# Turning matmuls from 32-bit exponentials, and a softmax over two halves of the keys, in an attention kernel with mixed heads

## The chip, the cores and the metric

The kernel runs on one core of a Trainium2 chip. A core has TensorE (PE; PEld is its loading of weights), VectorE (DVE), ScalarE (ACT), GpSimd (POOL) and SyncE (SP), which only issues transfers here. The metric is the device time of one execution in microseconds; a smaller one is better.

## The reference

Input is x of (4, 2048, 256). A layer of attention with 16 heads of 16 is followed by a soft mixture of 16 experts; each is added to its input and normalised. The part that the change touches is the attention, where the heads are mixed before and after the softmax:

```python
logits = jnp.einsum('bhid,bhjd->bhij', q, k) * SCALE
logits = jnp.einsum('bhij,gh->bgij', logits, Wpre)
attn = jax.nn.softmax(logits, axis=-1)
attn = jnp.einsum('bhij,gh->bgij', attn, Wpost)
out = jnp.einsum('bhij,bhjd->bhid', attn, v)
```

The softmax runs over the 2048 keys j. Everything is float32.

## The kernel before

Each batch element (4 of them) is worked off in three stages: the projections to K, Q and V, a long loop over tiles, and the mixture's experts over all rows. The loop is nearly all of the time. A tile is 8 queries x 16 mixed heads, 128 rows, against all 2048 keys; a batch element has 256 tiles (16 groups `it` of 16 slots `t`), 1024 in all. In slot T each engine runs a list written out by hand in its `slot`, for tile T and for the tiles one and two before it; the engines meet through counting semaphores.

For one tile:

- GpSimd mixes Q with `Wpre` into `at` and splits it into the float16 parts `AH` and `AL` (L431, L439, L444), seven slots ahead.
- TensorE makes the scores in four chunks `c` of 512 keys: `scores`, six float16 matmuls each (L1177), into `psS`. `psS` has five banks, so that chunk 0 has one for even and one for odd tiles.
- VectorE takes the maximum of each chunk (`chunk_max`, L794), the largest of the four (`row_bound`, L798) and scales it to the shift `nmax` (L805).
- ScalarE takes the exponentials with that shift into `pr`, float32, in three instructions of 512, 1024 and 512 keys with their sums (`exps`, L596).
- ScalarE casts `pr` to float16, `ph` (`highs`, L619). The rest `pr - ph` goes to `pl`: 1536 keys on VectorE (`low`, L845), 512 on GpSimd (L501).
- VectorE adds the sums and inverts them (L830, L837). The post-mixing weights `rt` times this inverse are made as `rp` on GpSimd (L509), as float16 `rh` on ScalarE (L626), and their rest `rl` on GpSimd (L517).
- TensorE turns the tile: `turn` mixes the heads and brings the keys onto the partitions, two slots later, in two halves `hf` of 8 key blocks. The exponentials are the stationary operand, 64 rows x 128 keys, the weights `r` the moving one of 64 columns; `ih` selects one of two row groups of 64 rows, each with its own bank of `psP` (L1197). Three products, `ph*rh`, `ph*rl` and `pl*rh`, are added up.
- ScalarE writes the float16 upper part of `psP` into `big` (`mixed_high`, L607), VectorE the rest (`mixed_low`, L814). `psP` has one buffer: a half waits until VectorE has read out the one before it.
- Every eight tiles TensorE multiplies V with the result into `psO`, in four pieces (`output`, L1212). Once in sixteen slots the rows' own work goes along: `y` (L1223), two transposes (L1231, L1245), the logits of the experts (L1238). It uses `psM`, which is the same bank as `psO`.

TensorE's slot in order is: score chunks 0 and 1 of tile T, first half of `turn` for T-2, output pieces 0 and 1 where there are any, chunk 2, piece 2, chunk 3, second half of `turn`, piece 3, `y`.

In the stage of the experts L1329 multiplies float32 weights of 64 columns with 16 moving ones; its matmuls go to two column groups.

Of the kernel before, what the change touches and what calls it, by code (L numbers as in the profile page):

```python
# [51 lines left out]
LC = 3  # L52
NL = LC * CW
# [18 lines left out]
EXPS = ((1, 2), (2, 4), (0, 1))  # L72
NE = len(EXPS)
# [9 lines left out]
def seq_layer(nc, x, xT, wqk, wv, bqk, bv, wpre, wpost, imask, wout, bout, gamma, beta, mu, scale,  # L83
              w1, b1, w2, b2, cos_t, sin_t, ident_d, out):
    ctx = ExitStack()
    with ctx:
# [26 lines left out]
        rh = sb("rh", [P, 4, HP], F16)  # L113
        rl = sb("rl", [P, 4, HP], F16)
# [15 lines left out]
        mx = sb("mx", [P, 2, NC])  # L130
        top = sb("top", [P, 1])
        nmax = sb("nmax", [P, 2])
        sums = sb("sums", [P, 2, NE])
        tot = sb("tot", [P, 1])
        rec = sb("rec", [P, 2])
        rp = sb("rp", [P, HP])
# [68 lines left out]
        psS = ctx.enter_context(nc.psum_tensor("psS", [P, NC + 1, CW], F32))  # L205
# [3 lines left out]
        psM = psO  # L209

        def bank(t, c):

            return NC if c == 0 and t % 2 else c

# [20 lines left out]
        s_rs = sem("s_rs")  # L235
        s_rh = sem("s_rh")
        s_rp = sem("s_rp")
        s_rl = sem("s_rl")
        s_ph = sem("s_ph")
        s_pl = sem("s_pl")  # L240
        s_plg = sem("s_plg")
# [34 lines left out]
        FROM_ONE = [s_A, s_rs, s_rh, s_rl, s_pl, s_plg, s_D, s_F, s_y, s_mx, s_exp, s_ph,  # L276
# [117 lines left out]
        def _(g):  # L394
# [5 lines left out]
            with g.Fori(0, B) as b:  # L400
# [95 lines left out]
                def low(T, t, early):  # L496

                    g.wait_ge(s_ph, T * 3 + 3 + 1)
                    if not early:
                        g.wait_ge(s_D, (T - 1) * 2 + 1)  # L500
# [3 lines left out]
                def post(T, t):  # L504

                    g.wait_ge(s_rs, T * 2 + 2 + 1)
                    g.wait_ge(s_rl, T + 1)
# [3 lines left out]
                def post_low(T, t, early):  # L511

                    g.wait_ge(s_rp, T + 1)
                    g.wait_ge(s_rh, T + 1 + 1)
                    if not early:
                        g.wait_ge(s_D, (T - 3) * 2 + 1)
                    g.tensor_tensor(rl[:, t % 4, :], rp[:, :], rh[:, t % 4, :], ALU.subtract).then_inc(s_rl, 1)  # L517

                def slot(it, t, first, work, live=True):

                    T = (b * NIT + it) * TI + t
                    if live:
# [4 lines left out]
                    roots(t, work, 1)  # L527
                    if live:
                        mixq_low(it, t + LEAD)
                    roots(t, work, 2)  # L530
                    if work is not None and t == POOL_SLOT["bias"]:
                        add_bias(work)
                    if not (first and t < 1):
                        post(T - 1, (t - 1) % TI)
                        post_low(T - 1, (t - 1) % TI, first and t < 5)
                        low(T - 1, (t - 1) % TI, first and t < 3)
                    roots(t, work, 3)
# [16 lines left out]
                post((b * NIT + NIT) * TI - 1, TI - 1)  # L554
                post_low((b * NIT + NIT) * TI - 1, TI - 1, False)
                low((b * NIT + NIT) * TI - 1, TI - 1, False)
# [8 lines left out]
        def _(a):  # L565
            barrier(a, 1)
            with a.Fori(0, B) as b:
# [17 lines left out]
                def exps(T, t, n, early):  # L585

                    c0, c1 = EXPS[n]
                    cs = slice(c0 * CW, c1 * CW)
                    if n == 0:
                        a.wait_ge(s_mx, T * 6 + 6 + 1)  # L590
                        if not early:
                            a.wait_ge(s_rs, (T - 1) * 2 + 1)
                            a.wait_ge(s_pl, (T - 1) * 2 + 1)
                            a.wait_ge(s_plg, T - 1 + 1)
                    s0 = bank(t, c0)
                    a.activation(pr[:, t % 2, cs], psS[:, s0:s0 + c1 - c0, :].rearrange("p c n -> p (c n)"), ACT.Exp,  # L596
                                 bias=nmax[:, t % 2:t % 2 + 1], scale=SSCALE,
                                 accum_out=sums[:, t % 2, n:n + 1]).then_inc(s_exp, 1)
# [11 lines left out]

                def highs(T, t, part, early):

                    cs = (slice(0, N2), slice(N2, NL), slice(NL, N))[part]
                    halves = (1, 2, 2)[part]
                    if part == 0:
                        a.wait_ge(s_exp, T * NE + NE + 1)
                    if not early:
                        a.wait_ge(s_D, (T - 2) * 2 + halves + 1)
                    a.activation(ph[:, t % 2, cs], pr[:, t % 2, cs], ACT.Copy).then_inc(s_ph, 1)  # L619

                def post_high(T, t, early):

                    a.wait_ge(s_rs, T * 2 + 2 + 1)
                    if not early:
                        a.wait_ge(s_D, (T - 3) * 2 + 1)
                    a.activation(rh[:, t % 4, :], rt[:, :], ACT.Copy, scale=rec[:, t % 2:t % 2 + 1]).then_inc(s_rh, 1)  # L626
# [19 lines left out]
                def slot(it, t, first, work, live=True):  # L646
# [6 lines left out]
                    def mixed(d, c):  # L653
                        if not (first and t < d):
                            mixed_high(T - d, (t - d) % TI, c, G + (t - d) // TG)

                    mixed(2, 2)
                    if not (first and t < 1):
                        post_high(T - 1, (t - 1) % TI, first and t < 5)
                    if live:  # L660
                        exps(T, t, 0, early)
                    mixed(2, 3)
                    if live:
                        exps(T, t, 1, early)
                        exps(T, t, 2, early)
                    mixed(1, 0)
                    if work is not None and t == ACT_SLOT["turn_u"]:
                        turn(work)
                    mixed(1, 1)
                    if work is not None and t == ACT_SLOT["weigh"]:  # L670
                        weigh(work)
                    if live:
                        highs(T, t, 0, early)
                        highs(T, t, 1, early)
                        highs(T, t, 2, early)
# [10 lines left out]
                Tl = (b * NIT + NIT) * TI  # L686
                mixed_high(Tl - 1, TI - 1, 2, 0)
                mixed_high(Tl - 1, TI - 1, 3, 0)
# [19 lines left out]
        def _(v):  # L708
# [39 lines left out]
            with v.Fori(0, B) as b:  # L748
# [41 lines left out]
                def chunk_max(T, t, c, early):  # L790
                    v.wait_ge(s_S, T * NC + c + 1)
                    if c == 0 and not early:
                        v.wait_ge(s_mx, (T - 1) * 6 + 1)
                    v.tensor_reduce(mx[:, t % 2, c:c + 1], psS[:, bank(t, c), :], X, ALU.max).then_inc(s_mx, 1)  # L794

                def row_bound(T, t):
                    v.wait_ge(s_mx, T * 6 + 4 + 1)
                    v.tensor_reduce(top[:, 0:1], mx[:, t % 2, :], X, ALU.max).then_inc(s_mx, 1)  # L798

                def shift(T, t, early):  # L800

                    v.wait_ge(s_mx, T * 6 + 5 + 1)
                    if not early:
                        v.wait_ge(s_exp, (T - 1) * NE + 1)
                    v.tensor_scalar(nmax[:, t % 2:t % 2 + 1], top[:, 0:1], -SSCALE, LIFT * math.log(2.0),  # L805
                                    ALU.mult, ALU.add).then_inc(s_mx, 1)
# [21 lines left out]
                def total(T, t):  # L828
                    v.wait_ge(s_exp, T * NE + NE + 1)
                    v.tensor_reduce(tot[:, 0:1], sums[:, t % 2, :], X, ALU.add).then_inc(s_rs, 1)  # L830

                def recip(T, t, early):

                    v.wait_ge(s_rs, T * 2 + 1 + 1)
                    if not early:
                        v.wait_ge(s_rl, T - 2 + 1 + 1)
                    v.reciprocal(rec[:, t % 2:t % 2 + 1], tot[:, 0:1]).then_inc(s_rs, 1)  # L837

                def low(T, t, h, early):

                    cs = (slice(0, N2), slice(N2, NL))[h]
                    v.wait_ge(s_ph, T * 3 + h + 1 + 1)
                    if not early:
                        v.wait_ge(s_D, (T - 2) * 2 + h + 1 + 1)
                    v.tensor_tensor(pl[:, t % 2, cs], pr[:, t % 2, cs], ph[:, t % 2, cs], ALU.subtract)\  # L845
                        .then_inc(s_pl, 1)
# [163 lines left out]
                def slot(it, t, first, work, live=True):  # L1010
# [11 lines left out]
                    if one:  # L1022
                        total(T - 1, t_1)
# [380 lines left out]
```

## Time and profile before

| | |
|---|---|
| time, median of 3 runs | 9455.35 us (9444.43 to 9457.73) |
| the profiled execution | 9468.79 us, its span 9466.9 us |
| TensorE busy | 8530.5 us, 90% |
| VectorE busy | 8133.6 us, 86% |
| ScalarE busy | 7179.3 us, 76% |
| GpSimd busy | 5235.5 us, 55% |
| mean granted TensorE clock | 0.975 of full speed |

A share is an average over stages. Matmuls are pipelined, so their durations overlap and a busy time counts the tail of the last one. "Idle before" in a group is time in which the engine had nothing running ahead of an instruction of the group, with the name of what it then waited for.

### The profile page before, as it was taken

The page shows a single profiled execution, that of the slowest core. Times are in us where ns is not written, and L with a number is a line of the kernel's source. Part 1 is how long each engine was busy: PE and PEld are TensorE (multiplying, and loading weights), DVE is VectorE, ACT ScalarE, POOL GpSimd, SP SyncE. Part 2 cuts the span into 40 slices and gives each one's busy share as a digit, 9 for nine tenths or more (in the row PEclk, how much of TensorE's full clock was granted, in tenths as well). Part 3 has the DMA queues.
Part 4 walks back from the last instruction along what each step waited for, and adds up shares of the span by engine and source line. Part 5 has one row for each costly group of instructions (what it writes and reads, how often), then busy time and mean ns, then how long its engine had stood idle before and what let it go on. Part 6 is the DMA issues. An engine that isn't in the chain of part 4 may idle for free.

```text
span 9466.9 us, 411153 instructions
## 1 busy us (share of the span) xinstructions
PE 8530.5 (90%) x158060; PEld 4596.5 (49%) x158060; DVE 8133.6 (86%) x16365; ACT 7179.3 (76%) x14720; POOL 5235.5 (55%) x8933
## 2 busy tenths in 40 slices
PE   7999999997799999999779999999978999999996
PEld 3545454544454544454445454545444544544444
DVE  7888988896789898889679888888967988898886
ACT  5887888885588788888558888888845888888884
POOL 5555655553555565555255555555525555555552
PEclk9999999998899999999899999999989999999998
DMA  0000000001000000000100000000020000000002
GB/s 29 7 9 8 8 7 8 8 7 66 20 7 8 8 8 7 9 7 7 66 21 7 8 8 8 7 9 8 8 69 16 7 8 8 9 7 8 7 9 73
DMA packets 101109, 144.57 MB, mean 15 GB/s; under 512 B 8096, under 2 KB 90656, under 8 KB 96800
## 3 DMA queue, kind: packets, MB, share of 16 engines
q1 hardware_dynamic: 99104, 117.57, 3.7%
q8 instruction: 1290, 21.14, 0.9%
q14 instruction: 715, 5.86, 0.2%
HBM read 75.60 MB, written 41.94 MB: 12 GB/s over the span
## 4 chain that ended last, share of the span: by engine, by line
DVE 35%; PE 33%; issue 20%; ACT 7%; DVEq 2%; SPq 1%; DMA 1%; POOL 1%; ACTq 1%; POOLq 0%
PE psS L1177 16%; DVE mx L794 13%; DVE big L814 10%; PE psP L1197 7%; PE psO L1212 6%; DVE pl L845 5%; ACT pr L596 3%; ACT big L607 2%; PE psO L1223 1%; DVE top L798 1%; ACT rh L626 1%; PE psS L1316 1%; DVE rec L837 1%; PE psS L1151 1%; PE psS L1345 1%
## 5 line engine op out<-in xcount | busy, mean ns | idle before, releaser
L607 ACT ACTIVATE big<-psP 128x512 f16<-128x512 f32 x4096 | 2335.3, 595 | 1543.5 <-PE psP L1197 798.3
L814 DVE SCALAR_TENSOR_TENSOR big<-psP,big 128x512 f16<-128x512 f32 x4096 | 2650.0, 679 | 462.8 <-ACT big L607 459.4
L794 DVE TENSOR_REDUCE mx<-psS 128x1 f32<-128x512 f32 x4096 | 2718.4, 680 | 239.4 <-PE psS L1177 230.6
L1177 PE MATMUL psS<-KH,AH 128*128 128x512 f16 x8192 | 2478.0, 384 | 380.6 <-ACT pr L596 288.9
L596 ACT ACTIVATE pr<-psS,nmax 128x512 f32<-128x512 f32 (+1 forms) x3072 | 2527.7, 833 | 119.2 <-DVE nmax L805 104.5
L517 POOL TENSOR_TENSOR rl<-rp,rh 128x64 f16<-128x64 f32 x1024 | 811.7, 793 | 3115.3 <-issue 1823.7
L1177 PE MATMUL psS<-KH,AL 128*128 128x512 f16 x8192 | 2446.3, 380 | 0.0
L1177 PE MATMUL psS<-KL,AH 128*128 128x512 f16 x8192 | 2445.7, 380 | 0.0
L619 ACT ACTIVATE ph<-pr 128x512 f16<-128x512 f32 (+1 forms) x3072 | 2145.4, 772 | 0.1
L845 DVE TENSOR_TENSOR pl<-pr,ph 128x1024 f16<-128x1024 f32 (+1 forms) x2048 | 2003.9, 979 | 53.9 <-issue 26.0
L1197 PEld LDWEIGHTS psP<-rh,ph 64*128 64x128 f16 x32768 | 1433.7, 95 | 1106.8 <-DVE big L814 915.1
L1197 PE MATMUL psP<-rh,ph 64*128 64x64 f16 x32768 | 1679.5, 192 | 200.7 <-DVE big L814 167.3
L1197 PE MATMUL psP<-rl,ph 64*128 64x64 f16 x32768 | 1660.0, 190 | 0.0
L1197 PE MATMUL psP<-rh,pl 64*128 64x64 f16 x32768 | 1660.0, 190 | 0.0
L1197 PEld LDWEIGHTS psP<-rl,ph 64*128 64x128 f16 x32768 | 1462.7, 95 | 0.0
L1197 PEld LDWEIGHTS psP<-rh,pl 64*128 64x128 f16 x32768 | 1462.0, 95 | 0.0
L1177 PEld LDWEIGHTS psS<-KH,AL 128*128 128x128 f16 x8192 | 803.5, 98 | 977.1 <-issue 16.7
L1177 PEld LDWEIGHTS psS<-KL,AH 128*128 128x128 f16 x8192 | 803.8, 98 | 973.3 <-issue 11.6
L501 POOL TENSOR_TENSOR pl<-pr,ph 128x512 f16<-128x512 f32 x1024 | 1274.1, 1244 | 1.4 <-issue 1.4
L1177 PEld LDWEIGHTS psS<-KH,AH 128*128 128x128 f16 x8192 | 561.8, 98 | 1219.6 <-ACT pr L596 761.7
L431 POOL TENSOR_TENSOR at<-Q,wpre_q 128x128 f32<-128x128 f32 x2048 | 1105.5, 559 | 46.0 <-DVEq L295 20.5
L444 POOL TENSOR_TENSOR AL<-at,AH 128x256 f16<-128x256 f32 x1024 | 688.7, 673 | 63.9
(136 smaller groups left out, 6195.1 us busy)
## 6 DMA issues: line engine op xcount, KB each, us to landing
ph<-in_xT SPq DMA_DIRECT2D x16, 512.0 KB, 4.5
xr<-in_x SPq DMA_DIRECT2D x64, 128.0 KB, 2.1
d_x<-x SPq DMA_DIRECT2D x64, 128.0 KB, 1.7
d_xn<-xn SPq DMA_DIRECT2D x64, 128.0 KB, 1.7
d_lg<-lg SPq DMA_DIRECT2D x64, 128.0 KB, 1.7
d_ct<-cT SPq DMA_DIRECT2D x64, 128.0 KB, 2.1
Q<-in_w SPq DMA_DIRECT2D x8, 1024.0 KB, 12.0
out<-V SPq DMA_DIRECT2D x16, 512.0 KB, 3.3
```

Source lines behind the costliest of these rows:

```text
L431: g.tensor_tensor(v, Q[:, :, bass.ds(i0, HQ)].unsqueeze(2).broadcast_to([P, KT, H, HQ]), wpre_q[:, :].unsqueeze(1).unsqueeze(3).broadcast_ ...
L444: g.tensor_tensor(AL[:, t % TG, :, :], at[:, :, :], AH[:, t % TG, :, :], ALU.subtract).then_inc(s_A, 1)
L501: g.tensor_tensor(pl[:, t % 2, NL:N], pr[:, t % 2, NL:N], ph[:, t % 2, NL:N], ALU.subtract).then_inc(s_plg, 1)
L517: g.tensor_tensor(rl[:, t % 4, :], rp[:, :], rh[:, t % 4, :], ALU.subtract).then_inc(s_rl, 1)
L596: a.activation(pr[:, t % 2, cs], psS[:, s0:s0 + c1 - c0, :].rearrange("p c n -> p (c n)"), ACT.Exp, bias=nmax[:, t % 2:t % 2 + 1], scale=S ...
L607: a.activation(PT[:, hf * JH:(hf + 1) * JH, :, 0, i0:i0 + HQ], psP[:, ih, :].rearrange("p (j g i) -> p j g i", j=JH, g=H), ACT.Copy, scale ...
L619: a.activation(ph[:, t % 2, cs], pr[:, t % 2, cs], ACT.Copy).then_inc(s_ph, 1)
L794: v.tensor_reduce(mx[:, t % 2, c:c + 1], psS[:, bank(t, c), :], X, ALU.max).then_inc(s_mx, 1)
L814: v.scalar_tensor_tensor(out=PT[:, js, :, 1, i0:i0 + HQ], in0=psP[:, ih, :].rearrange("p (j g i) -> p j g i", j=JH, g=H), scalar=MDROP, in ...
L845: v.tensor_tensor(pl[:, t % 2, cs], pr[:, t % 2, cs], ph[:, t % 2, cs], ALU.subtract)\
L1177: mm = pe.matmul(psS[:, bank(t, c), :], A_[:, k8, k, :], K_[:, k, c * CW:(c + 1) * CW], start=n == 0, stop=n == 5)
L1197: mm = pe.matmul(psP[:, ih, j * HP:(j + 1) * HP], p_[rows, t % 2, cs], r_[rows, t % 4, :], start=n == 0, stop=n == 2, tile_position=(ih * ...
```

## The change

The exponentials go to TensorE as float32, without `ph` and `pl`, and so do the weights, without `rh` and `rl`: `turn` has one float32 product where three float16 ones stood. The softmax is taken over two halves of 1024 keys. The first half's exponentials use the first half's maximum, the second's the maximum over both; the factor between them, `f0`, enters the sum on GpSimd and the weights of the first half, so that `rp` now holds two sets of weights. ScalarE makes the shifts `nb` and the factor. The upper parts of tile T-2 are all taken in slot T. `psS` has four banks, and `psM` one of its own.

```diff
-        psS = ctx.enter_context(nc.psum_tensor("psS", [P, NC + 1, CW], F32))
+        psS = ctx.enter_context(nc.psum_tensor("psS", [P, NC, CW], F32))
-        psM = psO
+        psM = ctx.enter_context(nc.psum_tensor("psM", [P, CW], F32))
...
@@ GpSimd @@
-                    g.tensor_tensor(pl[:, t % 2, NL:N], pr[:, t % 2, NL:N], ph[:, t % 2, NL:N],
-                                    ALU.subtract).then_inc(s_plg, 1)
...
-                    g.tensor_scalar(rp[:, :], rt[:, :], rec[:, t % 2:t % 2 + 1], None, ALU.mult).then_inc(s_rp, 1)
...
-                    g.tensor_tensor(rl[:, t % 4, :], rp[:, :], rh[:, t % 4, :], ALU.subtract).then_inc(s_rl, 1)
+                    g.tensor_scalar(tot[:, p:p + 1], sums[:, p, 0:1], f0[:, p:p + 1], sums[:, p, 1:2],
+                                    ALU.mult, ALU.add).then_inc(s_tot, 1)
...
+                    g.tensor_tensor(rr[:, p, 0:1], rr[:, p, 1:2], f0[:, p:p + 1], ALU.mult).then_inc(s_r0, 1)
...
+                    g.tensor_tensor(rp[:, t % 4, :, :], rt[:, :].unsqueeze(1).broadcast_to([P, 2, HP]),
+                                    rr[:, t % 2, :].unsqueeze(2).broadcast_to([P, 2, HP]), ALU.mult).then_inc(s_rp, 1)
@@ ScalarE @@
+                def bound(T, t, h):
...
+                    a.wait_ge(s_mx, T * 3 + 2 * h + 1 + 1)
+                    a.activation(nb[:, p, h:h + 1], top[:, p, m:m + 1], ACT.Copy, bias=LIFT * math.log(2.0),
+                                 scale=-SSCALE).then_inc(s_nb, 1)
+                def exps(T, t, h, early):
...
+                    a.wait_ge(s_nb, T * 2 + h + 1 + 1)
...
+                    a.activation(pr[:, p, h * N2:(h + 1) * N2], psS[:, 2 * h:2 * h + 2, :].rearrange("p c n -> p (c n)"),
+                                 ACT.Exp, bias=nb[:, p, h:h + 1], scale=SSCALE,
+                                 accum_out=sums[:, p, h:h + 1]).then_inc(s_exp, 1)
+                def factor(T, t, early):
...
+                    a.activation(f0[:, p:p + 1], nb[:, p, 0:1], ACT.Exp, bias=nb[:, p, 1:2], scale=-1.0).then_inc(s_f, 1)
...
-                    a.activation(ph[:, t % 2, cs], pr[:, t % 2, cs], ACT.Copy).then_inc(s_ph, 1)
...
-                    a.activation(rh[:, t % 4, :], rt[:, :], ACT.Copy, scale=rec[:, t % 2:t % 2 + 1]).then_inc(s_rh, 1)
@@ VectorE @@
-                    v.tensor_reduce(mx[:, t % 2, c:c + 1], psS[:, bank(t, c), :], X, ALU.max).then_inc(s_mx, 1)
+                    v.wait_ge(s_S, T * NC + 2 * h + 2)
+                    v.tensor_reduce(top[:, t % 2, h:h + 1], psS[:, 2 * h:2 * h + 2, :].rearrange("p c n -> p (c n)"),
+                                    X, ALU.max).then_inc(s_mx, 1)
...
-                    v.tensor_tensor(pl[:, t % 2, cs], pr[:, t % 2, cs], ph[:, t % 2, cs], ALU.subtract)\
-                        .then_inc(s_pl, 1)
@@ TensorE @@
-                        last = (0, 1, 2, 2)[c]
-                        pe.wait_ge(s_exp, (T - 1) * NE + last + 1)
+                        pe.wait_ge(s_exp, (T - 1) * 2 + c // 2 + 1 + 1)
...
-                        for n, (p_, r_) in enumerate(((ph, rh), (ph, rl), (pl, rh))):
-                            for ih in range(2):
-                                rows = slice(ih * HP, (ih + 1) * HP)
-                                mm = pe.matmul(psP[:, ih, j * HP:(j + 1) * HP], p_[rows, t % 2, cs],
-                                               r_[rows, t % 4, :], start=n == 0, stop=n == 2,
-                                               tile_position=(ih * HP, 0))
+                        for ih in range(2):
+                            rows = slice(ih * HP, (ih + 1) * HP)
+                            mm = pe.matmul(psP[:, ih, j * HP:(j + 1) * HP], pr[rows, t % 2, cs],
+                                           rp[rows, t % 4, hf, :], start=True, stop=True,
+                                           tile_position=(ih * HP, 0))
```

## Rows read from the trace of the kernel before

**Rows 1.** The page: busy us, share of the span, instructions.
```profile
PE 8530.5 (90%) x158060; PEld 4596.5 (49%) x158060; DVE 8133.6 (86%) x16365; ACT 7179.3 (76%) x14720; POOL 5235.5 (55%) x8933
```
**Rows 2.** Busy time by stretch: stretch, its us, PE, PEld, DVE, ACT, POOL, clock, DMA, GB/s.
```profile
3000.00:3400.00 400.00, 374.09 (x7187) 199.24 (x7179) 354.33 (x718) 322.04 (x663) 231.44 (x405) 0.99 0.03 7
```
**Rows 3.** The same stretch, the turning matmuls of L1197 alone: PE, PEld, clock.
```profile
3000.00:3400.00 400.00, 81.57 (x4486) 70.44 (x4477) 0.99 0.03 7
```
**Rows 4.** Order in time, PE: start us, us, engine, line, operation, shapes, count.
```profile
3026.02 0.59 PE L1177 MATMUL psS<-KH,AH 128*128 128x512 f16 x2
...
3028.70 0.20 PE L1197 MATMUL psP<-rh,ph 64*128 64x64 f16 x2
...
3029.39 0.19 PE L1197 MATMUL psP<-rh,pl 64*128 64x64 f16 x2
3029.51 0.60 PE L1177 MATMUL psS<-KH,AH 128*128 128x512 f16 x2
```
**Rows 5.** Chain that ended last, 3000 to 3060 us: start us, us, what.
```profile
3012.53 1.01 PE psO L1212 x64
...
3024.26 1.92 PE psO L1223 x8
```
**Rows 6.** Waits, 3000 to 3400 us: who for whom, total us, times, longest.
```profile
ACT big L607 <- PE psP L1197: 40.1, 61, 5.8
PEld psP L1197 <- DVE big L814: 40.1, 72, 1.5
PEld psS L1177 <- ACT pr L596: 36.7, 43, 3.9
```
**Rows 7.** Groups by shape, 3000 to 3400 us: busy us, mean ns | idle before.
```profile
L794 DVE TENSOR_REDUCE mx<-psS 128x1 f32<-128x512 f32 x188 | 124.7, 680 | 12.0 <-PE psS L1177 11.6
L814 DVE SCALAR_TENSOR_TENSOR big<-psP,big 128x512 f16<-128x512 f32 x186 | 120.6, 680 | 19.9 <-ACT big L607 19.8
...
L607 ACT ACTIVATE big<-psP 128x512 f16<-128x512 f32 x187 | 106.6, 595 | 75.3 <-PE psP L1197 40.1 <-PE psO L1212 32.6
...
L845 DVE TENSOR_TENSOR pl<-pr,ph 128x1024 f16<-128x1024 f32 x46 | 56.6, 1231 | 1.6 <-issue 0.4
...
L596 ACT ACTIVATE pr<-psS,nmax 128x1024 f32<-128x1024 f32 x46 | 51.4, 1118 | 0.0
...
L845 DVE TENSOR_TENSOR pl<-pr,ph 128x512 f16<-128x512 f32 x46 | 32.8, 714 | 2.4 <-issue 2.4
...
L596 ACT ACTIVATION_READ_ACCUMULATOR pr<-psS,nmax 128x1 f32 x139 | 29.1, 210 | 0.0
...
L626 ACT ACTIVATE rh<-rt,rec 128x64 f16<-128x64 f32 x46 | 15.6, 338 | 0.0
...
L798 DVE TENSOR_REDUCE top<-mx 128x1 f32<-128x4 f32 x46 | 7.2, 157 | 1.6
```
**Rows 8.** Single lines: duration ns min/median/max, starts, forms; last, L1329 in time.
```profile
L1177 PE MATMUL psS<-KH,AH x373: 379/379/634, 3000.2 to 3399.8; 128*128 128x512 f16 x187
L1197 PE MATMUL psP<-rh,ph x16: 190/190/200, 3002.9 to 3003.6; 64*128 64x64 f16 x16
L1197 PEld LDWEIGHTS psP<-rh,ph x16: 92/95/95, 3002.9 to 3003.5; 64*128 64x128 f16 x16
L1223 PEld LDWEIGHTS psO<-wout_s,ot x512: 186/190/190, 255.2 to 9369.5; 128*128 128x128 f32 x171
L1223 PE MATMUL psO<-wout_s,ot x512: 379/379/483, 255.2 to 9369.7; 128*128 128x256 f32 x171
L1231 PEld LDWEIGHTS psO<-ident,xn x128: 137/142/229, 327.0 to 9377.1; 128*128 128x128 f32 x128
L1329 PEld LDWEIGHTS psS<-big,Q x64: 132/138/138, 9429.2 to 9431.0; 128*64 128x64 f32 x64
L1329 PE MATMUL psS<-big,Q x64: 209/209/230, 9429.2 to 9431.0; 128*64 128x16 f32 x64
...
9429.15 2.06 PE L1329 MATMUL psS<-big,Q 128*64 128x16 f32 x64 [0.78 <-DVE big L1089]
```

More of the change, by code:

```diff
@@ L129, in seq_layer @@
         ones = sb("ones", [P, P])
[L130 to L136, printed above, removed]
+        top = sb("top", [P, 2, 3])
+        nb = sb("nb", [P, 2, 2])
+        sums = sb("sums", [P, 2, 2])
+        f0 = sb("f0", [P, 2])
+        tot = sb("tot", [P, 2])
+        rr = sb("rr", [P, 2, 2])
+        rp = sb("rp", [P, 4, 2, HP])
         ot = sb("ot", [P, GQ, P])
@@ L527, in slot @@
                     roots(t, work, 1)
+                    if one:
+                        first_half(T - 1, t_1)
                     if live:
@@ L530, in slot @@
                     roots(t, work, 2)
+                    if one:
+                        post(T - 1, t_1, first and t < 5)
                     if work is not None and t == POOL_SLOT["bias"]:
                         add_bias(work)
[L533 to L536, printed above, removed]
                     roots(t, work, 3)
@@ L553, in _ @@
                     slot(NIT - 1, t, False, NIT - 2, t + LEAD < TI)
-                post((b * NIT + NIT) * TI - 1, TI - 1)
-                post_low((b * NIT + NIT) * TI - 1, TI - 1, False)
-                low((b * NIT + NIT) * TI - 1, TI - 1, False)
+                slot(NIT, 0, False, None, False)
                 add_bias(NIT - 1)
@@ L685, in _ @@
                 slot(NIT, 0, False, None, False)
-                Tl = (b * NIT + NIT) * TI
-                mixed_high(Tl - 1, TI - 1, 2, 0)
-                mixed_high(Tl - 1, TI - 1, 3, 0)
+                slot(NIT, 1, False, None, False)
                 turn(NIT - 1)
@@ L788, in _, with half_max @@
                 barrier(v, b * MEET + 2)
[L790 to L793, printed above, removed]
-                    v.tensor_reduce(mx[:, t % 2, c:c + 1], psS[:, bank(t, c), :], X, ALU.max).then_inc(s_mx, 1)
-                def row_bound(T, t):
[L797 to L806, printed above, removed]
+                def half_max(T, t, h):
+                    v.wait_ge(s_S, T * NC + 2 * h + 2)
+                    v.tensor_reduce(top[:, t % 2, h:h + 1], psS[:, 2 * h:2 * h + 2, :].rearrange("p c n -> p (c n)"),
+                                    X, ALU.max).then_inc(s_mx, 1)
+                def row_bound(T, t):
+                    v.wait_ge(s_mx, T * 3 + 2 + 1)
+                    v.tensor_tensor(top[:, t % 2, 2:3], top[:, t % 2, 0:1], top[:, t % 2, 1:2], ALU.max).then_inc(s_mx, 1)
                 def mixed_low(T, t, c):
@@ L1014, in slot @@
                     two = not (first and t < 2)
-                    one = not (first and t < 1)
+                    one = not (first and t < 1) and (live or t < 1)
                     t_1, t_2 = (t - 1) % TI, (t - 2) % TI
-                    if two:
-                        low(T - 2, t_2, 1, first and t < 4)
                     if live:
-                        chunk_max(T, t, 0, first and t < 2)
+                        half_max(T, t, 0)
                     rows(t, work, 0)
-                    if one:
-                        total(T - 1, t_1)
                     if t % TG == 3 and not (first and t < TG):
                         out_copy((b * NIT + it) * 2 + t // TG - 1, (t // TG + 1) % 2, b * NIT + it - (1 if t < TG else 0))
-                    if live:
-                        chunk_max(T, t, 1, first and t < 2)
-                    rows(t, work, 1)
-                    if one:
-                        recip(T - 1, t_1, first and t < 3)
                     if two:
@@ L1033, in slot @@
                         mixed_low(T - 2, t_2, 1)
-                    rows(t, work, 2)
-                    if live:
-                        chunk_max(T, t, 2, first and t < 2)
-                        chunk_max(T, t, 3, first and t < 2)
-                    if live:
-                        row_bound(T, t)
-                    if live:
-                        shift(T, t, first and t < 2)
-                    if one:
-                        low(T - 1, t_1, 0, first and t < 3)
+                    rows(t, work, 1)
+                    if one:
+                        recip(T - 1, t_1)
+                    if live:
+                        half_max(T, t, 1)
+                        row_bound(T, t)
+                    rows(t, work, 2)
                     if two:
                         mixed_low(T - 2, t_2, 2)
+                        mixed_low(T - 2, t_2, 3)
                     rows(t, work, 3)
-                    if two:
-                        mixed_low(T - 2, t_2, 3)
                 for t in range(TI):
@@ L1056, in _ @@
                 slot(NIT, 0, False, None, False)
-                Tl = (b * NIT + NIT) * TI
-                low(Tl - 1, TI - 1, 1, False)
-                for c in range(NC):
-                    mixed_low(Tl - 1, TI - 1, c)
+                slot(NIT, 1, False, None, False)
                 out_copy((b + 1) * (NIT * 2) - 1, 1, b * NIT + NIT - 1)
@@ L1176, in scores @@
                         for k in range(KT):
-                            mm = pe.matmul(psS[:, bank(t, c), :], A_[:, k8, k, :], K_[:, k, c * CW:(c + 1) * CW],
+                            mm = pe.matmul(psS[:, c, :], A_[:, k8, k, :], K_[:, k, c * CW:(c + 1) * CW],
                                            start=n == 0, stop=n == 5)
@@ L1224, in y, with turn_u @@
                     mm.then_inc(s_y, 1)
[L1226 removed]
+                def turn_u(r):
                     R = b * NIT + r
[L1228 removed]
                     pe.wait_ge(s_xn, R + 1)
@@ L1259, in slot @@
                     if live:
-                        scores(T, t, 0, first and t < 2)
+                        scores(T, t, 0, first and t < 1)
                         scores(T, t, 1, first and t < 1)
@@ L1263, in slot @@
                         turn(T - 2, t_2, 0, fresh)
-                    if t % TG == 2 and not (first and t < TG):
-                        if t == 2:
-                            pe.wait_ge(s_CTc, b * NIT + it - 1 + 1)
-                        else:
-                            pe.wait_ge(s_t1, b * NIT + it + 1)
                     pieces(0, 1)
@@ L1295, in _ @@
                 Tl = (b * NIT + NIT) * TI
-                pe.wait_ge(s_CTc, (b + 1) * NIT - 1 + 1)
                 output(Tl, (b + 1) * (NIT * 2) - 1, range(NC))
-                for work in (y, lambda r: turn_u(r, 2), logits, turn_c):
+                for work in (y, turn_u, logits, turn_c):
                     work(NIT - 1)
```

128 lines of the change are left out of this document (45 added, 83 removed).

## The prediction

> **What bounds the kernel now.** I read the page first for the shares, then the busy times of a settled stretch inside the big loop, then the waits of that stretch, then the order of the instructions through one slot, and last the durations of those operations that say something about 32-bit weights.
>
> The page puts TensorE at 90% of the span with VectorE at 86% close behind [rows 1], so the two have to be told apart inside the loop. In the stretch from 3000 to 3400 us TensorE is busy for 374 of 400 us, VectorE for 354, ScalarE for 322 and GpSimd for 231 [rows 2]. The turning matmuls are 96 a slot and 4486 of them lie in the stretch [rows 3], so it holds 46.7 slots and one slot is 8.57 us; per slot that is VectorE 7.6, ScalarE 6.9 and GpSimd 4.95 us. There are 4 x 16 x 16 = 1024 slots, so the loop is 1024 x 8.57 = 8776 us of the 9467 us span, and some 690 us are the setup, the projections and the feed-forward ends, which the change leaves alone.
>
> A busy TensorE counts the tail of each matmul, so I rebuild its slot from starts. One block of 12 score matmuls begins at 3026.02 and the turning half behind it at 3028.70, 2.68 us later; the half lasts until the next score matmul at 3029.51, 0.81 us [rows 4]. Inside the half the first pair starts at 28.70 and the 24th at 29.39: 0.030 us a pair, 0.70 us for 23 steps, and 0.11 us of fixed cost at the ends. Two blocks and two halves make 6.98 us. An output piece of 64 matmuls is 1.01 us and there are four in eight slots, 0.51 us a slot; y is 1.92 us once in sixteen slots [rows 5], and with the two transposes and the logits, which I put together at a little less than y (8 records to its 8, most of them shorter: 1.76), that is 0.23 us a slot. TensorE's work is thus 7.72 us of 8.57, and 0.85 us are waits. What it waits for in the stretch is VectorE's lower parts out of psP (40 us of the weight loads' idle time) and ScalarE's exponentials (37 us), while ScalarE waits 40 us for the turning matmuls [rows 6]: the loop is a ring in which TensorE has nine tenths of the work. Relief on the other engines can give back at most the 0.85 us. Work added to TensorE is paid in full.
>
> **The change, part by part.** *Removed from the other engines.* Per slot after: ScalarE has four upper parts of 0.595, two exponentials of 1.118 with an accumulator read of 0.21 each [rows 7], and three one-column activations. None of those is in the trace; the accumulator read, 0.21, is below them and the 64-column `rh`, 0.338, above. I take 0.25, because both rows are near. Sum 2.38 + 2.66 + 0.75 = 5.8 us. VectorE has two maxima over 1024 keys; the 1024 and 512 forms of `pl` differ by 0.52, so one is 0.68 + 0.52 = 1.20 (no less than the 0.68 of a 512 form, no more than two of them, 1.36); with four lower parts of 0.68 and two small steps (0.16 each, as `top` is now) that is 5.4 us. No DMA is touched. GpSimd loses a 512-wide subtraction and two 64-wide steps and gets three small ones; even with nothing taken off and three times 0.34 on top it would be at 6 us. All three lie far under TensorE. Their removal alone is worth 0 to 0.85 us a slot.
>
> *Turning matmuls.* Before, a half is 8 key blocks x 3 products x 2 row groups, 48 matmuls, 24 on each row group. After, it is 8 x 2 matmuls with float32 on both sides. The float32 matmuls of this trace leave two records each: y is four in the code and eight in the chain [rows 5]. So a half becomes 32 load-and-multiply records, 16 on each row group, not 48. What counts is the time of one record.
>
> - The moving side. A float32 matmul of 256 columns takes 379 ns, the same as a float16 one of 512 columns [rows 8], so a record streams each column twice. 64 columns cost what 128 float16 ones would: twice the present 27 to 30 ns, 53 to 60 ns.
> - The weight side. A load of 128 float16 columns takes 95 ns, one of 64 float32 columns 138, one of 128 float32 columns 190, and one of 128 float32 columns in a transpose 142 [rows 8]. 64 more float32 columns are 52 ns more, 0.81 ns a column, or two cycles of the granted 2.4 GHz. 128 columns make 107 ns; the transposes have it at half that. Independently, the first float32 matmul of y takes 483 ns in place of 379 because its weights are not there yet, 104 ns more; the first float16 turning matmul takes 200 in place of 190, 10 ns more [rows 8]. Two rows that do not know of each other give 104 and 107.
> - Together. The 64 matmul records of L1329 (64 float32 weight columns, 16 moving) lie on two column groups, half on each, and 63 steps take 2.06 less one duration of 0.21, 1.85 us [rows 8]: 29 ns a step, 59 ns between two on the same group. That is the 53 ns of the load and 6 more, with the 13 ns stream hidden under it and the other group's load beside it. So in tiled mode the load sets the pace. For 128 columns it would be 107 + 2 to 6 = 109 to 113 ns; I take 111. The ends are the bare load, 107, and the whole 59 doubled, 118.
> - Both row groups. Before, the first two matmuls of a half both take 200 ns; were the second load behind the first, the second would be 20 ns late. L1329 shows the same for column groups. I take the two row groups as working at the same time.
>
> A half is then 16 x 0.111 + 0.11 = 1.89 us against 0.81, and the slot's work is 7.72 + 2 x 1.08 = 9.88 us.
>
> The Trainium skill (TensorE: Matmul & The Clock Gate, Weight-path perf modes) has fast weight loads only for 128 weights whose type is not FP32, which speaks against this change. Its section LDWEIGHTS (loading the stationary operand) gives columns over 1.2, 107 ns for 128, and the sum by it is the one above; the rows of y and L1329 agree with 104 and 107 ns.
>
> *The waits that are left.* psP still has one buffer. From the last turning matmul's end to the next half there are two upper parts and a lower part, 0.60 + 0.60 + 0.68, and about 0.3 us of hand-over, 2.2 us; the score block that covers it is 2.68 us. It holds if both engines are free at that moment. ScalarE's exponentials of the half are about 2.7 us behind a turning half (two upper parts, the small shift, 1.33 us), and TensorE needs 2.68 + 1.89 = 4.6 us before it asks for the upper parts of the next; the scores ask for the freed bank later still. VectorE's second maximum ends 1.2 us after the score block, and the turning half beside it is now 1.9 us, so the lower parts are not held up. Giving up the fifth psS bank takes nothing, since the first exponentials are done a whole turning half before their bank is wanted. With psM apart, nothing before the output pieces waits. On GpSimd the sum of a tile is needed a whole slot before `rp` is. I put 0.2 us where 0.85 is now: rows work and the pieces still shift things. The ends are 0 and all of the 0.85.
>
> *Sum.* 9.88 + 0.2 = 10.1 us a slot, 1.53 more than 8.57, times 1024 = 1567 us. The profiled execution took 9469 us, its span and 2 us around it, 0.14% over the median; on the median of 9455 the forecast is 11,020 us, 16.6% slower.
>
> **Rivals.**
> 1. *The load hides (not slower).* If a 128-column float32 load on one row group ran under the stream of the matmul before it in the 56 ns of two passes, a half would be 16 x 0.056 + 0.11 = 1.01 us, the work 8.12 and the slot 8.32: 9455 - 1024 x 0.25 = 9,200 us. The case decides at 64 ns a record, where the slot is again 8.57. For it: y keeps 216 ns steps, so loads do hide there. Against it: there the stream is 213 ns, longer than the load, and L1329, where it is shorter, runs at the load's pace. 7%. [...]
> 2. *Load and stream one after the other.* 107 + 53 + 6 = 166 ns, a half of 2.77, work 11.64, with 0.2 of waits 11.84: 12,800 us. L1329's step of 59 is under 53 + 13 = 66, which speaks against it. 7%.
> 3. *The row groups share the load path.* 32 x 0.111 + 0.11 = 3.66 a half, 13.4 a slot: 14,400 us. The two 200 ns are of float16 loads only. 6%.
> 4. *The waits stay.* All 0.85 us of them: 10.73 a slot, 11,670 us. Its place is psP; the 0.5 us of cover above would have to fail. 10%.
> 5. *The clock.* The granted clock is 0.99 in the stretch, the higher level, with TensorE busy all through [rows 2]; if it fell to 1.2 GHz during the halves, each would double, to 13.7 a slot and 14,700 us. 3%.
>
> **How the numbers follow.** My own case has 67%, and reaches from 16 x 0.107 + 0.11 = 1.82 a half with no waits (9.74 a slot, 10,650 us) to 118 ns a record with half of the waits (10.53, 11,460). With rival 4 it is 77%. The range takes in both and their corners: below to 10,450, for a cheaper fixed end of a half, above to 11,950, for 118 ns with all waits (10.95 a slot, 11,890). Of the remaining 23% a little falls inside. Faster by over 0.2%, about what a measurement of this kernel can tell from no change: 5%, nearly all of rival 1; within it 2%; slower 93%.
>
> **What would show it.** Steps of 109 to 113 ns between turning records of one row group, with two groups a few ns apart; halves of 1.9 us; TensorE's share above 93% while VectorE falls under 60%; hardly any wait for L814 or L596; a slot near 10.1 us. The prediction is wrong if records step by 56 or by 166 ns, if the two row groups take turns, or if waits on psP persist although the other engines are half idle.

## The result and the profile after

The changed kernel takes 11,043.6 us (11,041.6 to 11,045.8, four runs) against 9,454.0: a ratio of 1.1683, 95% interval 1.1663 to 1.1704, 1590 us slower. The forecast was 11,020 us, within 10,450 to 11,950.

The page of the changed kernel, busy time and shares, beside [rows 1]:

```profile
PE 10611.8 (96%) x125292; PEld 6945.7 (63%) x125292; DVE 6091.4 (55%) x10221; ACT 5223.1 (47%) x11648; POOL 3188.2 (29%) x8933
```

The other three engines have lost a quarter of their work and more, and TensorE has gained 2081 us of busy time with 32,768 fewer records. The stretch from 3000 to 3400 us of the changed kernel, as in [rows 2], and what was waited for in it, beside [rows 6]:

```profile
3000.00:3400.00 400.00, 400.00 (x4853) 261.68 (x4852) 224.29 (x376) 200.62 (x450) 120.17 (x345) 1.00 0.02 5
```

```profile
ACT big L610 <- PE psP L1133: 154.8, 70, 3.9
...
PEld psP L1133 <- issue: 34.1, 81, 0.4
```

TensorE is busy for all 400 us. No line of this stretch names it as waiting for ScalarE or VectorE any more, and ScalarE waits 155 of the 400 us for its turning matmuls: the ring has been broken. The chain that ended last in the changed kernel, beside [rows 5] (start us, us, what):

```profile
3021.37 2.70 PE psS L1118 x12
3024.07 1.93 PE psP L1133 x32
3026.00 1.90 PE psO L1148 x128
3027.90 1.40 PE psS L1118 x6
3029.30 1.01 PE psO L1148 x64
3030.31 1.40 PE psS L1118 x6
3031.71 1.93 PE psP L1133 x32
```

The score blocks and the output pieces are what they were; a turning half has 32 records and lasts 1.93 us, not 0.81. The same half in the order of time, and the line by itself:

```profile
3024.00 2.00 PE L1133 MATMUL psP<-rp,pr 64*128 64x64 f32 x32
```

```profile
L1133 PEld LDWEIGHTS psP<-rp,pr x2570: 182/188/188, 3000.9 to 3400.0; 64*128 64x128 f32 x198
L1133 PE MATMUL psP<-rp,pr x2568: 272/272/320, 3000.9 to 3399.9; 64*128 64x64 f32 x198
```

From the first start to the last are 2.00 - 0.27 = 1.73 us, 15 steps on each row group. In the trace the first of them is 0.160 us and the other 14 are 0.112, and the starts on the two row groups are 6 to 7 ns apart. The load is recorded with 188 ns, as y's loads of 128 float32 columns were with 190 [rows 8].

The first and the last score matmul of the first batch element, 256 slots, give the mean slot (both a little low, by some 0.15%, as the last start lies not quite 256 slots behind the first). Before, then after:

```profile
L1177 PE MATMUL psS<-KH,AH x2048: 379/379/634, 94.4 to 2256.2; 128*128 128x512 f16 x187
```

```profile
L1118 PE MATMUL psS<-KH,AH x2048: 379/379/634, 95.8 to 2647.6; 128*128 128x512 f16 x187
```

2161.8 / 256 = 8.44 us before and 2551.8 / 256 = 9.97 us after: 1.53 us a slot, about 1567 us of the 1590.

### The profile page after: what moved, and what is told of

Same layout as the page of the kernel before. It is cut to its first block, busy times and chain, and to the rows that moved or that the text cites. A ratio compares the mean times of both kernels' runs of the same rounds, so it can differ in the third digit from the quotient of the medians.

```text
span 11041.3 us, 318921 instructions
## 1 busy us (share of the span) xinstructions
PE 10611.8 (96%) x125292; PEld 6945.7 (63%) x125292; DVE 6091.4 (55%) x10221; ACT 5223.1 (47%) x11648; POOL 3188.2 (29%) x8933
## 4 chain that ended last, share of the span: by engine, by line
PE 94%; DVE 2%; issue 1%; SPq 1%; DMA 1%; POOL 1%; ACT 0%; POOLq 0%; DVEq 0%; ACTq 0%
PE psS L1118 50%; PE psP L1133 36%; PE psO L1148 5%; PE psM L1159 1%; PE psS L1093 1%; PE psS L1245 1%; PE psS L1274 1%; PE psM L1173 0%; DMA d_ct<-cT 0%; SPq L346 0%; DVE V L745 0%; SPq L348 0%; POOL at L419 0%; SPq L361 0%; PE psM L1166 0%
## 5 line engine op out<-in xcount | busy, mean ns | idle before, releaser
L1133 PEld LDWEIGHTS psP<-rp,pr 64*128 64x128 f32 x65536 | 3843.1, 189 | 898.9 <-issue 854.7
L1133 PE MATMUL psP<-rp,pr 64*128 64x64 f32 x65536 | 4127.1, 276 | 39.0 <-DVE big L787 30.8
L773 DVE TENSOR_REDUCE top<-psS 128x1 f32<-128x1024 f32 x2048 | 2508.5, 1225 | 1717.0 <-PE psS L1118 1717.0
L592 ACT ACTIVATE pr<-psS,nb 128x1024 f32<-128x1024 f32 x2048 | 2285.2, 1116 | 66.8
L1148 PE MATMUL psO<-big,V 128*32 128x128 f16 x32768 | 534.9, 220 | 6.1 <-issue 5.4
L1148 PEld LDWEIGHTS psO<-big,V 128*32 128x32 f16 x32768 | 466.1, 97 | 79.3 <-issue 61.8
L581 ACT ACTIVATE nb<-top 128x1 f32<-128x1 f32 x2048 | 418.5, 204 | 67.7 <-DVE top L773 43.0
L427 POOL CAST AH<-at 128x256 f16<-128x256 f32 x1024 | 407.0, 397 | 132.8 <-POOL at L419 132.8
L505 POOL TENSOR_TENSOR rp<-rt,rr 128x128 f32<-128x128 f32 x1024 | 410.2, 401 | 10.6 <-POOL rr L497 7.4
L592 ACT ACTIVATION_READ_ACCUMULATOR pr<-psS,nb 128x1 f32 x2048 | 394.1, 192 | 0.0
```

The lines of the kernel that those rows point to most:

```text
L427: g.tensor_copy(AH[:, t % TG, :, :], at[:, :, :]).then_inc(s_A, 1)
L505: g.tensor_tensor(rp[:, t % 4, :, :], rt[:, :].unsqueeze(1).broadcast_to([P, 2, HP]), rr[:, t % 2, :].unsqueeze(2).broadcast_to([P, 2, HP] ...
L581: a.activation(nb[:, p, h:h + 1], top[:, p, m:m + 1], ACT.Copy, bias=LIFT * math.log(2.0), scale=-SSCALE).then_inc(s_nb, 1)
L592: a.activation(pr[:, p, h * N2:(h + 1) * N2], psS[:, 2 * h:2 * h + 2, :].rearrange("p c n -> p (c n)"), ACT.Exp, bias=nb[:, p, h:h + 1], s ...
L773: v.tensor_reduce(top[:, t % 2, h:h + 1], psS[:, 2 * h:2 * h + 2, :].rearrange("p c n -> p (c n)"), X, ALU.max).then_inc(s_mx, 1)
L1133: mm = pe.matmul(psP[:, ih, j * HP:(j + 1) * HP], pr[rows, t % 2, cs], rp[rows, t % 4, hf, :], start=True, stop=True, tile_position=(ih * ...
```

## The experiments

Each is compared with the kernel before, measured beside it (medians of 9,446 to 9,463 us). Slots are worked out as above. e2 and e3 were run once each, so they have no interval; their rows are read more than their times.

**e1: the 32-bit turning alone.** The kernel before, with this in place of the three products, and without the casts and rests:

```diff
-                        for n, (p_, r_) in enumerate(((ph, rh), (ph, rl), (pl, rh))):
-                            for ih in range(2):
...
+                        for ih in range(2):
+                            rows = slice(ih * HP, (ih + 1) * HP)
+                            mm = pe.matmul(psP[:, ih, j * HP:(j + 1) * HP], pr[rows, t % 2, cs],
+                                           rp[rows, t % 4, :], start=True, stop=True,
...
```

> The kernel before with the 32-bit turning alone: chunk maxima, five score banks and one shift as before, without ph, pl, rh and rl; post makes the float32 weights on GpSimd. Theory (TensorE's turning matmuls set the slot, the halved softmax is beside the path): the same slot as the changed kernel, 9.97 us, 11,000 to 11,100 us. Rival (the halves' hand-over is what keeps TensorE without waits): with one maximum over all keys the exponentials come later, 0.3 to 0.8 us of waits come back, 11,350 to 11,850 us.

Measured: 11,194 us, ratio 1.1850 (1.1830 to 1.1869). The turning alone, with the one maximum, the five score banks and the lists of before, makes the whole loss and 150 us more. Where the 150 us lie, its chain shows:

```profile
3004.54 1.93 PE psP L1136 x32
3006.47 2.70 PE psS L1121 x12
3009.16 1.93 PE psP L1136 x32
3011.10 2.84 PE psS L1121 x12
```

The halves are the same 1.93 us, but every second score block has 0.14 us of wait in it; it is for the exponentials (17.0 us of the loads' idle time, 38 times in 400 us). 0.14 x 1024 = 143 us. How the exponentials come to be late, the first of these blocks shows:

```profile
3000.81 0.15 DVE L762 TENSOR_SCALAR nmax<-top 128x1 f32<-128x1 f32 x1
...
3001.75 0.60 ACT L587 ACTIVATE big<-psP 128x512 f16<-128x512 f32 x1 [3.54 <-PE psP L1136]
...
3002.24 0.68 ACT L576 ACTIVATE pr<-psS,nmax 128x512 f32<-128x512 f32 x1
...
3003.06 0.11 PEld L1121 LDWEIGHTS psS<-KH,AH 128*128 128x128 f16 x2 [0.46 <-ACT pr L576]
```

The shift is ready at 3000.96, but in ScalarE's list an upper part stands ahead of the exponentials, and it waits for the turning half, which ends at 3001.70. So neither range held: the theory was right about the slot, and the rival about a wait, at less than half of its least price.

**e2: both streams on one row group.**

```diff
-                            rows = slice(ih * HP, (ih + 1) * HP)
+                            rows = slice(0, HP)
...
-                                           tile_position=(ih * HP, 0))
+                                           tile_position=(0, 0))
```

> The changed kernel with both streams of turning matmuls on row group 0; the second bank of psP then holds the first group's products, so half of the attention is computed from wrong rows. Theory (the two row groups load and stream side by side, a record each 112 ns on its own group): 32 records one after the other, a half of 3.6 to 3.7 us, a slot of 13.4 us, 14,400 to 14,700 us. Rival (the load path is shared already): no change, 11,040 us.

Measured: 16,973 us in one run. Its chain:

```profile
3004.61 4.09 PE psS L1118 x12
3008.70 3.71 PE psP L1133 x32
3012.41 2.70 PE psS L1118 x12
3015.11 3.71 PE psP L1133 x32
```

A half is 3.71 us, as expected: 32 steps of 0.112 and the ends. The two row groups do load side by side in the changed kernel. The time is 2,300 us over the range because of the clock, which the theory did not have: 4.09 us for a block that takes 2.70 otherwise, and over the stretch

```profile
3000.00:3400.00 400.00, 400.00 (x3227) 282.73 (x3226) 141.97 (x235) 128.10 (x288) 74.53 (x218) 0.86 0.01 4
```

a granted clock of 0.86 of full speed with TensorE busy all the time, that is a part of it at 1.2 GHz. Over the whole run it is 0.843, for 0.977 in the changed kernel; 0.134 of 16,973 us are 2,270. At 2.4 GHz throughout, 2 x 2.70 + 2 x 3.71 + 0.74 = 13.6 us a slot would be 14,700 us.

**e3: twice the moving columns under the same loads.**

```diff
-                            mm = pe.matmul(psP[:, ih, j * HP:(j + 1) * HP], pr[rows, t % 2, cs],
-                                           rp[rows, t % 4, hf, :], start=True, stop=True,
+                            mm = pe.matmul(psP[:, ih, j_ * HP:(j_ + 2) * HP], pr[rows, t % 2, cs],
+                                           rp[rows, t % 4, :, :].rearrange("p s n -> p (s n)"), start=True, stop=True,
```

> The changed kernel with 128 moving columns in each turning matmul in place of 64 (both sets of weights at once, results laid over one another, so the attention is wrong); loads as they are. The stream of a record goes from 53 to 107 ns. Theory (the load of 107 ns sets the pace and the stream lies under it): the step stays at 112 to 115 ns, 11,040 to 11,200 us. Rival (load and stream add up, or the stream sets the pace with some fixed cost): the step becomes 160 to 170 ns, a half 2.75 us, 12,600 to 12,800 us.

Measured: 11,119 us. The half goes from 1.93 to 1.99 us:

```profile
3003.97 1.99 PE psP L1134 x32
3005.96 2.69 PE psS L1118 x12
```

Sixteen streams per row group have each become 53 ns longer, and the half has paid for one of them: the last, which has no load to lie under. The load sets the pace. (The two halves would make 2 x 0.06 x 1024 = 123 us for the 75 measured; the mean granted clock of this run was 0.981 for 0.977, which is worth some 40.)

**e4: float32r.** Exponentials and weights are written in this other four-byte type; the exponentials have a tile of their own for it.

```diff
-        rp = sb("rp", [P, 4, 2, HP])
+        rp = sb("rp", [P, 4, 2, HP], F32R)
+        ex = sb("ex", [P, 2, N], F32R)
```

> The changed kernel with the exponentials and the weights as float32r, whose products keep fewer bits than float32's; everything else as it is. Theory (the cost of float32 is two records a matmul, each at the pace of its load): one record a matmul, a load of 128 columns at one cycle a column (53 ns) if the two cycles belong to the two-part format, so a step of 56 to 59 ns, a half of 0.57 us, a slot of 7.2 to 7.5 us as the hand-over of psP (2.2 us) begins to show, 8,250 to 8,500 us. Rival (four bytes a weight cost two cycles whatever the format): one record at 112 ns, a half of 1.0 us, a slot of 8.1 us, 9,100 to 9,200 us. Second rival (float32r also leaves two records): no change, 11,040 us.

Measured: 9,201 us, ratio 0.9741 (0.9725 to 0.9758), 1 us above the first rival's 9,100 to 9,200. Its chain and its line:

```profile
3003.37 2.70 PE psS L1119 x12
3006.07 1.01 PE psP L1134 x16
```

```profile
L1134 PEld LDWEIGHTS psP<-rp,ex x1536: 182/188/331, 3002.3 to 3397.9; 64*128 64x128 f32 x192
```

There is one record a matmul, 16 in a half instead of 32, and the load takes 188 ns as before: the two cycles a column (107 ns for 128) are also those of float32r, and do not come with the two records. 8 x 0.112 + 0.11 = 1.01 us.

**e5: four tiles.** The same float32 sums, with loads of 64 columns. (`apart` is one more semaphore step of TensorE's in front of each half.)

```diff
+                    apart(pe)
...
+                        for ch in range(2):
...
+                                mm = pe.matmul(psP[ch * HP:(ch + 1) * HP, ih, j * HP:(j + 1) * HP],
+                                               pr[rows, t % 2, keys], rp[rows, t % 4, hf, :],
+                                               start=True, stop=True, tile_position=(ih * HP, ch * HP))
```

> The changed kernel with each turning matmul cut into two of 64 keys, which go to two column groups; with the two row groups that makes four tiles, each with 16 records a half whose loads have 64 columns. The sums are the same. Theory (the load of a tile sets its pace at two cycles a column, and tiles load side by side, as L1329's column groups did at 59 ns): a step of 59 ns in each tile, a half of 16 x 0.059 + 0.11 = 1.05 us, a slot of 9.97 - 2 x 0.88 = 8.2 us, 9,200 to 9,350 us. Rival (loads of the same rows are one after the other when they go to different column groups, as they read the same partitions): 128 columns' worth of load as now, a half of 1.93 us, 11,000 to 11,100 us. Second rival (a fixed cost per matmul of some 25 ns for all tiles together): 64 x 0.025 + 0.11 = 1.7 us a half, 10,570 us.

Measured: 9,530 us, ratio 1.0071 (1.0054 to 1.0088). Its line and its chain:

```profile
L1136 PEld LDWEIGHTS psP<-rp,pr x5952: 129/135/135, 3000.7 to 3398.7; 64*64 64x64 f32 x199
```

```profile
3001.86 2.70 PE psS L1118 x12
3004.55 1.09 PE psP L1136 x64
...
3030.36 1.44 issue
3031.80 1.29 PE psO L1151 x77
```

Twice the records in 0.84 us less. The load is 53 ns shorter (135 for 188), and four tiles load at the same time. 1.09 is close to the 1.05 expected. The time is 180 us over the range: 2 x 0.04 x 1024 = 82 us are the longer halves, and stretches like the 1.44 us named "issue" in the middle of an output piece are 120 us in the whole run, for 5 in the changed kernel (see the last section).

**e6: the halved softmax alone.** The changed kernel with the three float16 products, casts and rests put back in.

```diff
+                        highs(T, t, 0, early)
+                        highs(T, t, 1, early)
...
+                        low(T - 1, t_1, 0, first and t < 3)
+                        low(T - 1, t_1, 1, first and t < 3)
```

> The halved softmax alone: the changed kernel's order of slots, its bank for the rows' work and its two shifts, but turned with the three float16 products of before, with the casts on ScalarE, the rests on VectorE and GpSimd, and the float16 weights rh and rl both made on GpSimd. TensorE's work is back at 7.6 us a slot. Theory (halving is worth at most the waits of before, 0.8 us a slot): between 7.7 and 8.5 us a slot, 8,700 to 9,450 us, with ScalarE's list of 7.8 us next in line, so I expect some 9,100 us. Rival (the casts behind the second exponentials come too late in this order, and ScalarE becomes the bound): 8.6 us or more a slot, 9,600 us or more.

Measured: 9,920 us, ratio 1.0486 (1.0469 to 1.0504): the rival's time, but not its cause. ScalarE is busy for 305 of 400 us, and of the chain of the whole run it has 2%, VectorE 29%. In a stretch of it:

```profile
3042.44 1.24 DVE top L808
...
3045.09 1.96 DVE pl L848
3047.05 0.23 issue
3047.28 0.88 PE psP L1185 x48
```

The second maximum, the lower parts and then the rests of the exponentials stand in a row before the turning half that needs them.

**e8: one step moved.** `low` of the first half goes ahead of the second maximum.

```diff
                         recip(T - 1, t_1)
+                        low(T - 1, t_1, 0, first and t < 3)
```

> The halved softmax alone again, with one step moved: VectorE takes the rest pl of a tile's first half before the second maximum and no longer behind the lower parts. In the run before, TensorE waited 41.8 us in 400 for pl, with the chain going from the second maximum over the lower parts to pl. Theory (the place in VectorE's list costs those waits, halving itself costs nothing): 0.3 to 0.6 us a slot come back, 9,300 to 9,600 us, and no gain over before, since VectorE has 7.4 us of work a slot. Rival (VectorE's list is the bound in any order): within 60 us of 9,920 us, or worse, since the second maximum and with it the second exponentials come 1.2 us later.

Measured: 9,701 us, ratio 1.0252 (1.0235 to 1.0269). 219 us come back, so the order was a part of it; the kernel is still slower than before, and 100 us above the range. TensorE now waits for VectorE's lower parts instead (55.7 us of the loads' idle time in the stretch, and 21.0 of the matmuls'), and ScalarE's share of the chain of the whole run has gone from 2% to 21%. In two hand-written orders the halving gained nothing with float16 products; whether a third would has not been tried.

**e7: float16 in one product.** The rests of exponentials and weights are left out.

```diff
-        rp = sb("rp", [P, 4, 2, HP])
+        rp = sb("rp", [P, 4, 2, HP], F16)
...
-                    a.activation(pr[:, p, h * N2:(h + 1) * N2], psS
+                    a.activation(ph[:, p, h * N2:(h + 1) * N2], psS
```

> The changed kernel with exponentials and weights written as float16 and turned in one product; the rests of both are left out, so fewer bits reach the sums. Theory (float16 loads of 128 columns take a quarter and less of float32's, the stream of 27 ns sets the pace): a half of 8 x 0.029 + 0.11 = 0.34 us, TensorE's work 6.8 us a slot; the hand-over of psP, 2.2 us and the half, 2.5, fits under a score block of 2.69, so few waits: 6.8 to 7.2 us, 7,800 to 8,200 us. Rival (something in the new order of slots has a floor of its own that TensorE's long halves hid): 8 us a slot or more, 9,000 us or more.

Measured: 7,935 us, ratio 0.8387 (0.8373 to 0.8401). Its chain:

```profile
3003.02 2.70 PE psS L1118 x12
3005.71 0.00 issue
3005.72 0.41 PE psP L1133 x16
3006.12 2.70 PE psS L1118 x12
3008.82 0.34 PE psP L1133 x16
```

Same order of slots, same number of matmuls in `turn` as the changed kernel, only the type is another, and a half takes 0.34 us for 1.93. The slot is 6.98 us for 9.97; two halves make 3.18 us of difference, and the slot gives 2.99 of them.

**e9: float16 in two products.** `ph*rh` and `ph*rl`, the weights whole; only the rests of the exponentials are left out.

```diff
+                        for n, (p_, r_) in enumerate(((ph, rh), (ph, rl))):
```

> The changed kernel with exponentials written as float16 at once, and the weights as two float16 parts made on GpSimd, turned in two products; only the rests of the exponentials are left out. Against the one-product version TensorE has 8 more records on each row group a half: 16 x 0.029 + 0.11 = 0.58 us for 0.34. Theory (TensorE sets the slot): 6.98 + 0.48 to 0.6 = 7.5 us a slot, 8,400 to 8,550 us. Rival (GpSimd's longer chain from the sums to rl comes too late for the first half): above 8,800 us.

Measured: 8,411 us, ratio 0.8884 (0.8869 to 0.8899), 7.44 us a slot. Both float16 versions beat both kernels, and so does float32r. The float16 versions leave out rests that the kernel before carried; how exact float32r's products are was not measured.

## Why the prediction was right

**The load sets the pace: right.** The step is 0.112 us for a predicted 0.111 (0.109 to 0.113). e3 shows that the stream lies under it, e5 that it shortens with the columns of the load, e7 that it goes with the type. The rule of the Trainium skill (TensorE: Matmul & The Clock Gate, Weight-path perf modes) gives no fast load to FP32. The trace agrees: a load of 128 columns is recorded with 188 ns in float32 and with 95 in float16, and the same 16 matmuls take 1.93 us in the one type and 0.34 in the other. Rival 1, the hidden load, would have steps of 56 ns, and rival 2, load and stream in sum, 166; the 112 refute both, and e3, where twice the stream left the step as it was, refutes them again.

**Row groups side by side: right.** e2 doubles the steps on one group and nearly doubles the half, so rival 3's price was real and not paid.

**The half: a little small.** 1.93 us, not 1.89: 0.112 x 16 leaves 0.14 of ends where I had 0.11. I had carried the ends over from the float16 half, and they hold the last record's stream. Steps taken off in the same way, the ends are 0.11 us in e7 and in e4 (a stream of 27 ns, in e4 with the long load), 0.14 here (53 ns) and 0.20 in e3 (107 ns): they grow with the stream and hardly with the load.

**The waits: right in kind, too cautious in size.** I put 0.2 us; they are gone. 2 x 2.70 + 2 x 1.93 + 0.51 + 0.23 = 10.0 us of work against a slot of 9.97. What the slot has gained is 2 x (1.93 - 0.81) = 2.24 us of work less the 8.44 - 7.72 = 0.72 us of waits of before, 1.52. Rival 4 is refuted, and so is rival 5: the granted clock of the stretch is 1.00.

**The slot of before: mis-sized.** I had 8.57 us from a count of the turning records in one stretch, 4486 / 96. First and last starts give 8.44. No records are missing: the page has three groups like this one, 98,304 records, 96 for each of the 1024 slots.

```profile
L1197 PE MATMUL psP<-rh,ph 64*128 64x64 f16 x32768 | 1679.5, 192 | 200.7 <-DVE big L814 167.3
```

Slots are unequal (the one in eight with output pieces takes 12.3 us in the mean and the others 7.9, and the first 16 of a batch element have no rows' work), and so a stretch of 400 us is a poor sample. L1197 alone, in two others:

```profile
600.00:1000.00 400.00, 81.35 (x4470) 70.35 (x4472) 1.00 0.03 8
...
2500.00:2900.00 400.00, 83.57 (x4600) 72.21 (x4593) 1.00 0.02 6
```

These would give 8.59 and 8.35 us. The same 0.13 us stood too high in the slot after, 10.1 for 9.97, as the 0.2 us of waits less what the half lacked. The increase, 1.53 us, came out exact because the two errors cancelled, and 20 us of the forecast are the rounding of 10.08 to 10.1; that much of the agreement is luck.

**The other engines: right.** A maximum over 1024 keys takes 1225 ns for 1200, the small shift 204 and the factor 282 for 250 each; ScalarE's durations sum to 5.7 us for 5.8 (its busy time is 5.0 us a slot, since neighbours overlap). e7 shows what their relief is worth with TensorE out of the way, and here it was worth the 0.72 us of waits of before at most.

**What the halving was for: not predicted.** I counted it as nothing. e1 prices it, with all else that the change moves in the lists and banks, at 150 us (1.4%) beside the 32-bit turning: with one maximum over all keys and the lists of before, every second score block waits 0.14 us for exponentials. As these stand behind an upper part that waits for the turning half, moving them ahead of it might do the same; that was not tried.

## What to carry to other kernels

Where the moving side of a matmul is narrow, price the weight load, with its type: here a record with 128 columns of four bytes cost a step of 112 ns and one with 128 of two bytes a step of 29, load and stream together, so three float16 products (0.81 us a half) were cheaper than one float32 product (1.93). If the sums must stay float32, cut the weights into column groups so that loads run at the same time: that alone took 14% off the changed kernel. And take a loop's mean slot from the first and last starts of a whole loop, not from a short stretch, where unequal slots made an error of 1.5%.

## What the runs showed of the hardware that was not expected

- With all turning matmuls on one row group of 64 rows (e2), the granted clock was 0.86 although TensorE's rows show it busy for 400 of 400 us; the changed kernel, with both groups, had 1.00. Whether the inactive half of the array is the reason was not tried apart.
- A float32r load takes as long as a float32 one (188 ns for 128 columns), though its matmul is one record and not two.
- The output pieces sit idle before a matmul with "issue" as the reason. Before, after, and e5, from the groups of the whole run:

```profile
L1212 PE MATMUL psO<-big,V 128*32 128x128 f16 x32768 | 564.3, 221 | 83.8 <-issue 82.0
```

```profile
L1148 PE MATMUL psO<-big,V 128*32 128x128 f16 x32768 | 534.9, 220 | 6.1 <-issue 5.4
```

```profile
L1151 PE MATMUL psO<-big,V 128*32 128x128 f16 x32768 | 569.8, 221 | 121.8 <-issue 120.5
```

It does not go with the instructions in the program: e9 has 321,998 and 43 us, e1 has 324,725 and 1. It goes with how many records the turning half, and how fast, puts in front of a piece. Where they start at a step of 58 ns or less on each tile, it is 12 us with 16 records a half (e7), 43 with 32 (e9), 82 to 107 with 48 (before, e6, e8) and 120 with 64 (e5); at 112 ns a step it is 1 to 5 us with 16 or 32 (after, e1 to e4). That these are waits for instructions to arrive is what the numbers suggest; no run took it apart. They would be a ninth of the waits of before (82 / 1024 = 0.08 of 0.72 us a slot), which I had all put down to the ring.
